# Where the first turn of two heads stands in an attention slot

## What was changed

The first turn of two heads moves on TensorE from behind the eighth maximum tile (ahead of the last score tile) to behind the sixth maximum tile (ahead of the last weighted values). ScalarE's copy of it moves from ahead of the eighth exponential to between the sixth exponential and the sixth `p_hi`. The numbering of the fills follows. No instruction is added or removed.

```diff
--- before.py
+++ after.py
@@ -151,13 +151,13 @@
                 number("V", *values_second(g))
             if next_norm(g):
                 number("L", next_norm(g), 1)
+            if turned_late(g) is not None:
+                number("T", turned_late(g), 0)
             if values_first(g):
                 number("V", *values_first(g))
             if next_norm(g):
                 number("L", next_norm(g), 2)
                 number("L", next_norm(g), 3)
-            if turned_late(g) is not None:
-                number("T", turned_late(g), 0)
             if logits_of(g):
                 number("G", *logits_of(g))
             if projected_out(g):
@@ -726,6 +726,8 @@
                 if values_second(g):
                     value_high(*values_second(g))
                 exp_tile(n + 5)
+                if turned_late(g) is not None:
+                    heads_turned(turned_late(g), 0)
                 phi_tile(n + 5)
                 if next_norm(g):
                     norm_high(next_norm(g), 1)
@@ -737,8 +739,6 @@
                 phi_tile(n + 6)
                 if next_norm(g):
                     norm_high(next_norm(g), 3)
-                if turned_late(g) is not None:
-                    heads_turned(turned_late(g), 0)
                 exp_tile(n + 7)
                 if g + 1 < G:
                     crow(g + 1)
@@ -1269,6 +1269,8 @@
                 scores(g, 5)
                 if more:
                     max_tile(g + 1, 5)
+                if turned_late(g) is not None:
+                    turn_heads(turned_late(g), 0)
                 if g > 0:
                     weighted(g - 1, 3)
                 if next_norm(g):
@@ -1284,8 +1286,6 @@
                     max_tile(g + 1, 7)
                 if next_norm(g):
                     turn_norm(next_norm(g), 3)
-                if turned_late(g) is not None:
-                    turn_heads(turned_late(g), 0)
                 if logits_of(g):
                     router_logits(*logits_of(g))
                 scores(g, 7)
```

## What the kernel has to compute

```python
def _L0_attn_ref(inputs, w_qkv, w_o):          # inputs (8, 1024, 256), w_qkv (16, 3, 256, 64), w_o (1024, 256)
    proj = jnp.einsum('bpv,havn->bhapn', inputs, w_qkv)
    q, k, v = proj[:, :, 0], proj[:, :, 1], proj[:, :, 2]
    scores = jnp.einsum('bhqn,bhkn->bhqk', q, k) * scale        # scale = 1 / sqrt(64)
    attn = jax.nn.softmax(scores, axis=-1)
    out = jnp.einsum('bhqk,bhkn->bhqn', attn, v)
    concat = out.transpose(0, 2, 1, 3).reshape(b, p, h * n)
    return jnp.einsum('bpi,ij->bpj', concat, w_o)

h = _layernorm(x, axis=-1) * (1 + ca) + sa
x = x + ga * _L0_attn_ref(h, L0_attn_w_qkv, L0_attn_w_o)
h = _layernorm(x, axis=-1) * (1 + cb) + sb
x = x + gb * _L0_ffn_ref(h, ...)                                # router, top 512 tokens of each of 8 experts
```

## The kernel as it stood

| | before |
|---|---|
| median of 3 runs | 3626.39 us (3625.66 to 3628.04) |
| the profiled execution's own time | 3625.76 us |
| its span | 3623.9 us |
| granted TensorE clock, mean | 0.969 of full speed |
| TensorE busy | 3302.8 us, 91% |
| ScalarE busy | 2687.2 us, 74% |
| GpSimd busy | 2850.1 us, 79% |
| VectorE busy | 2300.2 us, 63% |

### Profiler output for the unedited kernel

The page is one execution under the profiler, slowest core; times in us unless marked ns, Lnnn a source line. Parts: engine busy times, 40 slices in busy tenths (PEclk is TensorE's granted clock), DMA queues, the critical chain, the costliest instruction groups (busy, mean ns, idle before and its releaser), DMA issues. The chain is left out here.

```text
span 3623.9 us, 77240 instructions
## 1 busy us (share of the span) xinstructions
PE 3302.8 (91%) x30155; PEld 2148.9 (59%) x30155; DVE 2300.2 (63%) x4535; ACT 2687.2 (74%) x2939; POOL 2850.1 (79%) x2134
## 2 busy tenths in 40 slices
PE   4899999999999999999999999999999999971787
PEld 1455666666666666666666666666666666661665
DVE  4666666666666666666666666666666666647564
ACT  2788888877888888877887788878887888840544
POOL 1698888987898879987898789887998779840554
PEclk7999999999999999999999999999999999985998
DMA  4212121222122121212122212212121212112353
GB/s 102 63 40 51 48 64 44 60 52 52 44 54 57 47 62 48 59 49 64 43 60 53 52 44 53 58 46 62 48 59 49 52 43 63 50 45 37 97 124 66
DMA packets 244243, 205.48 MB, mean 57 GB/s; under 512 B 65952, under 2 KB 238504, under 8 KB 243888
## 3 DMA queue, kind: packets, MB, share of 16 engines
q1 hardware_dynamic: 236208, 187.94, 20.6%
q0 software_dynamic: 7680, 12.72, 1.7%
HBM read 75.96 MB, written 23.39 MB: 27 GB/s over the span
## 5 line engine op out<-in xcount | busy, mean ns | idle before, releaser
L536 POOL TENSOR_TENSOR p_lo<-prob,p_hi 128x1024 f16<-128x1024 f32 x1020 | 2169.6, 2132 | 461.5 <-ACT p_hi L685 453.5
L822 DVE TENSOR_REDUCE row_max<-max_ps 128x1 f32<-128x512 f32 x2048 | 1314.8, 684 | 390.1 <-PE max_ps L1146 335.7
L679 ACT ACTIVATE prob<-st_ps,exp_scale 128x1024 f32<-128x1024 f32 x1024 | 1135.8, 1109 | 265.6 <-PE st_ps L1168 258.3
L685 ACT ACTIVATE p_hi<-prob 128x1024 f16<-128x1024 f32 x1024 | 1083.0, 1058 | 142.0 <-PE pv_ps L1202 86.3
L1193 PE MATMUL pv_ps<-v_all,p_hi 128*128 128x129 f16 x8144 | 628.2, 220 | 5.2 <-DVE pv_inv L836 4.5
L1146 PE MATMUL max_ps<-k_hl,q_hh 128*128 128x512 f16 x2048 | 614.0, 380 | 18.1 <-DVE row_max L822 7.9
L1168 PE MATMUL st_ps<-q_lc,k_h 128*128 128x512 f16 x2048 | 612.2, 381 | 9.1 <-ACT q_lc L644 8.4
L1161 PE MATMUL st_ps<-q_hh,k_hl 128*128 128x512 f16 x2048 | 610.6, 380 | 0.0
L1193 PEld LDWEIGHTS pv_ps<-v_all,p_hi 128*128 128x128 f16 x8144 | 507.4, 98 | 125.5 <-DVE pv_inv L836 32.7
L1202 PE MATMUL pv_ps<-v_all,p_lo 128*128 128x65 f16 x8144 | 415.3, 193 | 6.6 <-POOL p_lo L536 6.0
L1168 PEld LDWEIGHTS st_ps<-q_lc,k_h 128*128 128x128 f16 x2048 | 199.7, 98 | 255.6 <-ACT q_lc L644 20.5
(11 more groups left out here) (258 smaller groups left out, 3357.4 us busy)
## 6 DMA issues: line engine op xcount, KB each, us to landing
q_hh<-qk_hi SPq DMA_DIRECT2D x512, 64.0 KB, 2.0
k_hl<-qk_hi SPq DMA_DIRECT2D x256, 64.0 KB, 1.9
k_h<-qk_hi SPq DMA_DIRECT2D x256, 64.0 KB, 2.0
k_hl<-qk_lo SPq DMA_DIRECT2D x256, 64.0 KB, 2.1
q_lc<-qk_lo SPq DMA_DIRECT2D x256, 64.0 KB, 2.0
w_sb<-in_L_ffn_w_dram SPq DMA_DIRECT2D x16, 1024.0 KB, 6.4
w<-w_dram SPq DMA_DIRECT2D x126, 128.0 KB, 2.3
xin<-in_L_attn_inputs_dram SPq DMA_DIRECT2D x8, 1024.0 KB, 5.6
```

The source lines that it names most:

```text
L536: nc.gpsimd.tensor_tensor(p_lo[:, n % RP, :], prob[:, n % RB, :], p_hi[:, n % RP, :], ALU.subtract).then_inc(plo_ok, 1)
L679: nc.scalar.activation(prob[:, n % RB, :], st_ps[n % 2][:], ACT.Exp, scale=exp_scale[:, 0:1]).then_inc(exp_ok, 1)
L685: nc.scalar.activation(p_hi[:, n % RP, :], prob[:, n % RB, :], ACT.Copy).then_inc(phi_ok, 1)
L822: nc.vector.tensor_reduce(row_max[:, i, h:h + 1], max_ps[:, half_cols(h)], AX.X, ALU.max).then_inc(max_red, 1)
```

## Measured

Faster: a run takes 1.5% less time than it did.

| | before | after |
|---|---|---|
| median | 3626.90 us (3625.66 to 3628.04, 4 runs) | 3570.57 us (3568.55 to 3572.30, 4 runs) |
| ratio to before, 95% interval | | 0.9845 (0.9828 to 0.9862) |
| span of the profiled execution | 3623.9 us | 3568.4 us |
| TensorE busy | 3302.8 us | 3283.5 us |
| granted TensorE clock, mean | 0.969 | 0.968 |

What follows compares the result with a forecast made beforehand. TensorE was taken to set the pace in the attention slots. About 60 us over 59 even slots, less some 14 us for GpSimd, plus 4 to 9 us of refill, left about 51 us: 3575 us, range 3555 to 3602.

Steps and rivals of the forecast that it cites:

- TensorE sets the pace in these slots: In the attention slots TensorE is busy for 23 of 24 us; ScalarE waits for it far more than the reverse.
- The two waits are worth 1.0 us a slot, and a refill of the pipeline 0.1 to 0.2 us more: Turn's and projection's waits: about 60 us over 59 even slots; refill after a wait: 4 to 9 us over 45 slots.
- Neither wait comes back: At the turn's new mid-slot place its bank is long free and its heads are finished some 2 us before.
- The copy of 0.58 us costs ScalarE nothing: Ahead of the sixth p_hi, ScalarE's copy fits 0.70 us of idle time; the value fill behind has a few tenths slack.
- GpSimd takes two even slots in each of seven batches, 14 us: Where GpSimd is busy 24.00 of 24.00 us, the pair's last heads gate the next slot's turn; some 14 us struck.

## Review

### Why the prediction held, and where its steps were off

The cause of the gain is two waits of TensorE at the end of each even slot that projects. The turn of the heads was the next fill behind the value fill in the one bank that all small pieces share, so it waited 0.44 us for VectorE to read that fill out; and the output projection, the next fill behind the turn, waited 0.56 us for ScalarE to read the turn out. In the middle of the slot the bank is free when the turn comes, and the turn is read out long before the projection. The other part of the cause is on ScalarE: with the turn, its copy left the end of the slot, and with a ScalarE copy of about the same length put back there a pair lost 0.51 of the 1.21 us again. An ordinary pair of slots became 1.21 us shorter (47.08 to 45.87 us), and the whole kernel 56.3 us (3626.90 to 3570.57 us). With only ScalarE's copy moved one instruction earlier, so that the second wait alone goes, a pair became 0.59 us shorter and the kernel took 3597.18 us in place of 3627.91 us.

The Trainium skill, "Perfetto Trace Analysis", section Optimizing Tensor Performance, says that independent groups of matmuls should rotate through PSUM banks, so that one is read out while the next is computed. This kernel's fills have one bank only, and the trace agrees with the rule: 55.1 us of waits for the bank stood at these two places between 500 and 3200 us, and moving one fill away from its neighbours took 52.4 us of them.

The steps of the prediction, one by one:

- *TensorE sets the pace in these slots.* It does at the place of the change, but with little to spare: ScalarE's chain at the slot's end (seventh `p_hi`, eighth exponential, row of maxima) ends only 0.21 us before TensorE takes its result. With a ScalarE copy of 0.61 us put back ahead of the eighth exponential and everything else as changed, the kernel took 3603.49 us, 32.9 us more. By this run, taking both waits would have been worth about 0.70 us a pair (47.08 to 46.38 us) and not 1.21, had the copy stayed at that end of ScalarE's list. The prediction looked only at whether the copy costs something in its new place, not at what it freed in the old one.
- *The two waits are worth 1.0 us a slot, and a refill of the pipeline 0.1 to 0.2 us more.* Measured 1.21 us. What lies beyond the idle rows shows in the busy time: in such a pair TensorE is busy for 45.72 us in place of 46.05, with the same matmuls. Rows of score matmuls that follow each other take 0.59 us and start 0.43 us apart, so they overlap, and a wait takes that overlap away. The Trainium skill, "Perfetto Trace Analysis", section Identifying the Most-Contended Engine, warns that matmul busy time is not a good measure of how close a kernel is to its roofline, because matmuls are pipelined; the trace agrees in so far as the busy time fell with no work removed.
- *Neither wait comes back.* True but for the first slot of a batch. There a value fill stands ahead of the new place as well; the turn waits 0.4 us for it (6 times, 2.7 us), and the pair gains 0.70 us (0.95 us added, 1.65 us gone).
- *The copy of 0.58 us costs ScalarE nothing.* Right: the sixth `p_hi` behind it still sat idle for 0.65 us, and the value fill never waited for the copy.
- *GpSimd takes two even slots in each of seven batches, 14 us.* The mechanism was right, its count and size were not. It is one slot a batch, slot 6, in six batches, and it costs more than that slot's own gain: the pair 6 and 7 grew by 0.98 us where an ordinary one shrank by 1.21, so 2.2 us are lost each time, 13 us in all. GpSimd has a fixed amount of work there, so what TensorE wins ahead of it becomes a wait for the last heads (0.36 us in five of these six places before, 2.04 or 2.05 us in all six after). With the norms' row work on GpSimd cut to 2 of 256 columns, the change gave 75.0 us (3621.72 to 3546.70 us), and this pair gained 1.20 us like the others; of the 18.7 us more, these six pairs are 13. The even slot behind it, slot 8, kept its gain. That 14 us were struck and 13 were lost is luck: too many slots and too low a price cancelled.

The sum by these sizes, up to the last negated row maximum: 45 ordinary pairs at 1.21 us are 54.5 us and seven first slots at 0.70 us are 4.9 us; six pairs of 0.98 us go the other way, 5.9 us, and so do 0.4 us of the last pair, of which only the turn's new place lies ahead of that point. That leaves 53.1 us. The distance from the first to the last negated row maximum fell by 52.3 us; most of the missing 0.8 us is the TensorE clock (below). The profiled spans differ by 55.5 us, 3.2 us more. Of these, 1.45 us are the end of the last pair, whose waits went too: the score tile that splits its projection starts 2.37 us behind the last negation and not 3.82 us. The rest lies where the change does nothing.

The waits alone don't make the gain. In slots 2, 4, 6 and 8 of the first batch there is no projection yet. There, too, the turn's wait of 0.44 us went, but at 2, 4 and 8 a pair gained only 0.05 us, and at 6 it lost 0.43 us, with a new wait of 0.57 us for GpSimd's `p_lo`. In slot 2 the rows show why: without a projection TensorE reaches the row of maxima too early, and waits 0.88 us for VectorE in the even slot's end, where it had waited for nothing. Before and after, the row in which the even slot at 169 us ends:

```profile
169.47 0.61 PE L1153 MATMUL max_ps<-ident_bf,neg_max 128*1 128x128 bf16 x8
```

```profile
169.25 0.61 PE L1153 MATMUL max_ps<-ident_bf,neg_max 128*1 128x128 bf16 x8 [0.88 <-DVE neg_max L826]
```

What stays open: the first wait (turn behind the values) was not taken away alone. Its share is what the other runs leave, 0.62 us of a pair's 1.21 with the copy's time gone from the end of ScalarE's slot, and about 0.11 us (46.49 to 46.38 us) with that time there.

### What to carry to other kernels

Where small pieces of work share one buffer, two that stand side by side pay for each other's reading out; put them apart, with work of other buffers between them, so that the buffer is read out well before its next piece comes. Before counting such a wait as gain, look at the chain of the next engine at the same place (here 0.2 us behind) and at stretches in which another engine is full: a gain ahead of one turns into a wait behind it. Here the two waits were worth a little more than their idle rows (1.21 us for 1.00), as the matmuls on both sides of a wait no longer overlap.

### What the runs showed of the hardware

TensorE's granted clock falls from its upper level, 2.4 GHz, to the lower one, 1.2 GHz, for a few microseconds now and then, also where the idle times ahead of it are short. Windows of 10 us between 130 and 3150 us show five such falls before and eight after. All five before and five of the eight after stand directly behind the router logits (sixteen matmuls of 8 columns, before which TensorE had sat idle for 0.35 us); behind eight other such groups in each kernel the clock stayed at 1.00. One fall in the changed kernel, behind the router logits of slot 11 of batch 4, by the windows around it and the kernel before in the same stretch:

```profile
1908.00:1912.00 4.00, 3.65 (x28) 2.55 (x26) 3.14 (x7) 3.05 (x4) 4.00 (x5) 1.00 0.13 37
1912.00:1917.00 5.00, 5.00 (x27) 3.25 (x27) 0.59 (x4) 1.72 (x3) 4.67 (x4) 0.66 0.00 0
1917.00:1921.00 4.00, 4.00 (x19) 2.13 (x20) 2.38 (x4) 3.62 (x4) 2.13 (x1) 1.00 0.01 2
```

```profile
1941.00:1946.00 5.00, 5.00 (x33) 3.49 (x34) 1.65 (x5) 3.31 (x4) 4.32 (x3) 1.00 0.00 0
```

TensorE is busy for all of the 5 us, and the granted clock is 0.66 of full; at the same place the kernel before has 1.00. Two of the eight, at 639 and 1411 us, follow directly on the turn's new wait of 2.05 us for GpSimd, with TensorE busy for 2.95 and 3.01 of the 5 us ahead of them; behind the same wait in the other four batches the clock stayed at 1.00. The last, at 3145 us, follows a wait of 4.13 us for VectorE.

Outside slots 6 and 7 such a fall lengthens a slot interval by about 1.6 us (26.67 in place of 25.04 us in slot 12 after the change, 27.66 in place of 26.03 us in slot 0 before). Five falls of this kind stand on each side and cancel. The two behind the wait for GpSimd make the interval of slot 7 longer by 1.25 us (26.76 in place of 25.51 us), but the next interval gives 0.97 us of it back (22.81 in place of 23.78 us). The last lies behind the last negated row maximum. So up to there the clock takes some 0.6 us of the gain in this one execution.
